# Two heads' attention scores in 64-row tiles of TensorE, with the maxima matmuls interleaved between the scores

**Profiler page.** The page is one execution under the profiler, slowest core; times in us unless marked ns, Lnnn a source line. Parts: engine busy times, 40 slices in busy tenths (PEclk is TensorE's granted clock), DMA queues, the critical chain, the costliest instruction groups (busy, mean ns, idle before and its releaser), DMA issues.

```text
span 846.2 us, 13658 instructions
## 1 busy us (share of the span) xinstructions
PE 799.0 (94%) x4400; PEld 250.3 (30%) x4400; DVE 684.6 (81%) x803; ACT 602.6 (71%) x1128; POOL 140.8 (17%) x115
## 2 busy tenths in 40 slices
PE   4679999999999999999999999999999999999994
PEld 2222222222222333322222333332222222222222
DVE  5898888888888977888888887888888888888657
ACT  4357677777777676677777777677777777777791
POOL 3390000000001138260000134660000200000000
PEclk9699999999999999999999999999999999999997
DMA  3423111111002110041112210133111201110020
GB/s 92 167 94 120 36 36 36 31 31 34 23 27 81 43 36 27 19 177 36 36 36 64 61 30 10 36 103 116 31 33 34 78 27 35 36 36 26 27 73 25
DMA packets 30101, 44.48 MB, mean 53 GB/s; under 512 B 6088, under 2 KB 14312, under 8 KB 30052
## 3 DMA queue, kind: packets, MB, share of 16 engines
q1 hardware_dynamic: 26132, 30.79, 12.4%
q0 software_dynamic: 3920, 13.04, 4.5%
HBM read 24.89 MB, written 16.11 MB: 48 GB/s over the span
## 4 chain that ended last, share of the span: by engine, by line
PE 82%; DVE 9%; ACT 5%; issue 2%; DMA 1%; POOL 0%; SPq 0%; ACTq 0%; DVEq 0%
PE PV L517 28%; PE ST L504 26%; PE MX L460 22%; DVE NM L787 4%; ACT PT L652 3%; ACT E L667 2%; PE XB L560 1%; DVE RDEN L1005 1%; PE XB L491 1%; PE ST L557 1%; DVE stats L867 1%; PE XB L565 1%; PE XB L578 1%; PE XB L585 1%; DVE Z L1026 0%
## 5 line engine op out<-in xcount | busy, mean ns | idle before, releaser
L787 DVE TENSOR_REDUCE NM<-MX 128x1 f32<-128x1024 f32 x512 | 601.8, 1218 | 124.4 <-PE MX L460 121.2
L652 ACT ACTIVATE PT<-ST 128x512 f32<-128x512 f32 x1002 | 545.2, 597 | 198.1 <-PE ST L504 196.1
L504 PE MATMUL ST<-STQ,STK 128*128 128x512 bf16 x1002 | 315.5, 384 | 1.3 <-ACT PT L652 0.9
L460 PE MATMUL MX<-MXK,MXQ 128*128 128x512 bf16 x1024 | 269.1, 384 | 14.4 <-DVE NM L787 7.9
L517 PE MATMUL PV<-PT,VR 128*9 128x512 f32 x2048 | 267.7, 594 | 6.5 <-ACT E L667 6.5
L504 PEld LDWEIGHTS ST<-STQ,STK 128*128 128x128 bf16 x1002 | 82.2, 97 | 295.5 <-ACT PT L652 243.7
L460 PEld LDWEIGHTS MX<-MXK,MXQ 128*128 128x128 bf16 x1024 | 99.0, 98 | 142.5 <-DVE NM L787 21.4
L1115 POOL DMA_DIRECT2D ON<-head_sums x6 | 3.3, 549 | 364.7 <-DMA head_sums<-E 195.0
L517 PEld LDWEIGHTS PV<-PT,VR 128*9 128x9 f32 x2048 | 31.3, 88 | 68.0 <-issue 66.4
L1084 POOL TENSOR_TENSOR RN<-N,half_neg 128x64 f32<-128x64 f32 x4 | 42.2, 10562 | 35.5 <-ACT N L704 35.5
L667 ACT COPY E<-PV 128x512 f32<-128x512 f32 x32 | 19.0, 592 | 1.4 <-PE PV L517 1.4
(11 more groups left out here) (139 smaller groups left out, 270.1 us busy)
## 6 DMA issues: line engine op xcount, KB each, us to landing
STQ<-q_parts SPq DMA_DIRECT2D x64, 96.0 KB
STK<-k_parts SPq DMA_DIRECT2D x64, 96.0 KB
MXQ<-q_parts SPq DMA_DIRECT2D x62, 48.0 KB
MXK<-k_parts SPq DMA_DIRECT2D x62, 48.0 KB
VR<-VA SPq DMA_DIRECT2D x32, 72.0 KB
q_parts<-QB POOLq DMA_DIRECT2D x9, 256.0 KB, 3.2
q_parts<-QB POOLq DMA_DIRECT2D x3, 768.0 KB, 6.4
k_parts<-KB POOLq DMA_DIRECT2D x9, 256.0 KB, 4.0
```

The source lines that it names most:

```text
L460: last = nc.tensor.matmul(MX[:, hh, here], MXQ[:, u, hh, qt * 128:(qt + 1) * 128], MXK[:, u, here], start=True, stop=True)
L504: nc.tensor.matmul(score_bank(p, s, j), STK[:, u, s * 128:(s + 1) * 128], STQ[:, u, hh, half * HALF:(half + 1) * HALF], start=True, stop=T ...
L652: nc.scalar.activation(PT[:, s % 2, j, :], score_bank(p, s, j), ACT.Exp)\
L787: nc.vector.tensor_reduce(NM[:, u, c:c + 1], MX[:, hh, :], AX.X, ALU.max, negate=True)\
```

**Timings so far.**

| what | value |
|---|---|
| time, median of 3 runs | 848.58 us (847.98 to 851.92) |
| profiled execution, span from first to last instruction | 846.2 us |
| TensorE busy | 799.0 us (94%) |
| VectorE busy | 684.6 us (81%) |
| ScalarE busy | 602.6 us (71%) |
| mean granted TensorE clock, share of full speed | 0.984 |

**Computes.**

```python
# layer 1; layer 2 has the same core with other queries and a gate behind it
q = (x @ Wq.T + bq).reshape(b, s, 16, 8)      # b = 2, s = 1024
k = (x @ Wk.T + bk).reshape(b, s, 16, 8)
v = (x @ Wv.T + bv).reshape(b, s, 16, 8)
w = jnp.einsum('bshd,bzhd->bhsz', q, k) / jnp.sqrt(8.)
w = jax.nn.softmax(w, axis=-1)
vw = jnp.einsum('bhsz,bzhd->bshd', w, v)
```

**Patch.** Queries are no longer laid out with zeros for the other head: each head's queries and keys lie in 64 rows of one tile (rows 0 to 63 and 64 to 127), and each score or maxima matmul reads only its own head's rows (50 for scores, 24 for maxima). The maxima read the first 24 rows of the same tiles as the scores, so the separate tiles MXQ and MXK and their loads are gone, and the tiles have three buffers, loaded two pairs ahead. The value products read VA in place instead of a copy of it (VR). The order on TensorE becomes: two maxima matmuls of head 0, scores 0 and 1 (heads 1 and 0), two maxima matmuls of head 1, scores 2 and 3 (heads 0 and 1), the value products. The loops over pairs are unrolled.

```diff
+HEAD_ROWS = 64
+BUFS = 3
+SCORE_HEADS = (1, 0, 0, 1)
...
-        STQ = sb("STQ", [128, 2, 2, S], BF16)
-        STK = sb("STK", [128, 2, S], BF16)
-        MXQ = sb("MXQ", [128, 2, 2, S], BF16)
-        MXK = sb("MXK", [128, 2, S], BF16)
-        VR = sb("VR", [128, 2, VPAIR])
+        STQ = sb("STQ", [128, BUFS, S], BF16)
+        STK = sb("STK", [128, BUFS, S], BF16)
...
+            def maxima(pm, qt, hh):
...
+                rows = slice(HEAD_ROWS * hh, HEAD_ROWS * hh + MROWS)
+                wait(pe, mx_taken, 2 * TILES * pm + 2 * qt + hh - 1)
+                for kh in range(2):
+                    here = slice(kh * HALF, (kh + 1) * HALF)
+                    last = nc.tensor.matmul(MX[:, hh, here], STQ[rows, u, qt * 128:(qt + 1) * 128],
+                                            STK[rows, u, here], start=True, stop=True)
+                last.then_inc(mx_ready, 1)
...
-                    nc.tensor.matmul(score_bank(p, s, j), STK[:, u, s * 128:(s + 1) * 128],
-                                     STQ[:, u, hh, half * HALF:(half + 1) * HALF],
-                                     start=True, stop=True).then_inc(st_ready, 1)
...
+            def scores(p, s, j):
+
+                u, half, hh = p % BUFS, j // 2, SCORE_HEADS[j]
+                rows = slice(HEAD_ROWS * hh, HEAD_ROWS * hh + CROWS + 2)
+                n = 4 * TILES * p + 4 * s + j
+                if not wide(p, s):
+                    wait(pe, exp_done, n - 1)
...
+                nc.tensor.matmul(score_bank(p, s, j), STK[rows, u, s * 128:(s + 1) * 128],
+                                 STQ[rows, u, half * HALF:(half + 1) * HALF],
+                                 start=True, stop=True).then_inc(st_ready, 1)
...
-                    last = nc.tensor.matmul(PV[32 * g:32 * g + VROW, :], VR[:, u, v:v + VROW],
+                    last = nc.tensor.matmul(PV[32 * g:32 * g + VROW, :], VA[:, p, v:v + VROW],
                                             PT[:, s % 2, j, :], start=(s == 0), stop=(s == TILES - 1))
...
-                    scores(p, u, s, 0)
-                    for i, (ahead, qt) in enumerate(due(p, s)):
-                        if i == 1:
-                            scores(p, u, s, 1)
-                        if ahead <= left:
-                            maxima(p + ahead, (u + ahead) % 2, qt, it + (u + ahead) // 2)
-                    if len(due(p, s)) == 1:
-                        scores(p, u, s, 1)
+                    rows = [(p + ahead, qt, hh) for ahead, qt in due(p, s) for hh in range(2) if p + ahead < ALL_PAIRS]
+                    if rows:
+                        maxima(*rows[0])
+                    scores(p, s, 0)
+                    scores(p, s, 1)
+                    for r in rows[1:]:
+                        maxima(*r)
+                    scores(p, s, 2)
+                    scores(p, s, 3)
```

More of the change, by code:

```diff
@@ L91, in at_step @@
 def at_step(work, p, s):
-    return work.get((p, s), []) if isinstance(p, int) else []
+    return work.get((p, s), [])
 def extra_at(p, s):
-    return [EXTRA[p, s]] if isinstance(p, int) and (p, s) in EXTRA else []
+    return [EXTRA[p, s]] if (p, s) in EXTRA else []
 def extras_before(p, s=0):
@@ L105, in last_tile @@
 def last_tile(p, s, turning=False):
-    if not isinstance(p, int):
-        return None
     turned = (p if s >= TURN_STEP and not turning else p - 1, TURN_STEP)
@@ L113, in due @@
 def due(p, s):
-    if not isinstance(p, int) or p not in FIRST_STEPS:
+    if p not in FIRST_STEPS:
         return [(1 + (s + AHEAD) // TILES, (s + AHEAD) % TILES)]
@@ L234, in moe_attention_program @@
         small_ready = sem("small_ready")
-        ld_mx = [sem(f"ld_mx{u}") for u in range(2)]
-        ld_st = [sem(f"ld_st{u}") for u in range(2)]
+        ld_second = sem("ld_second")
+        ld_st = [sem(f"ld_st{u}") for u in range(BUFS)]
         ld_m = [sem(f"ld_m{u}") for u in range(2)]
@@ L265, in moe_attention_program @@
         g_dve, g_act, out_ready, out_stored = sem("g_dve"), sem("g_act"), sem("out_ready"), sem("out_stored")
[L267 to L276, removed]
         def xb_use(p, s):
@@ L285, in wait @@
         def wait(eng, s, value):
-            if not isinstance(value, int) or value > 0:
+            if value > 0:
                 eng.wait_ge(s, value)
@@ L295, in wide @@
         def wide(p, s):
-            return isinstance(p, int) and (p, s) >= (ALL_PAIRS - 2, TURN_STEP)
+            return (p, s) >= (ALL_PAIRS - 2, TURN_STEP)
         def score_bank(p, s, j):
@@ L306, in load_first @@
                     if MAIN_PARTS[kind][c] == part:
-                        rows = slice(64 * hh + DH * c, 64 * hh + DH * (c + 1))
+                        rows = slice(HEAD_ROWS * hh + DH * c, HEAD_ROWS * hh + DH * (c + 1))
                         head = slice(DH * hh, DH * (hh + 1))
-                        to, source = ((MXQ[rows, 0, hh, :], QB[head, part, :]) if kind == "q" else
-                                      (MXK[rows, 0, :], KB[head, 2 - part, :]))
+                        to, source = ((STQ[rows, 0, :], QB[head, part, :]) if kind == "q" else
+                                      (STK[rows, 0, :], KB[head, 2 - part, :]))
                         eng.dma_start(to, source).then_inc(ld_queries if (kind, part) == ("q", 0) else ld_first, 16)
@@ L336, in _, with load, load_shift, store_result @@
                     sp.dma_start(R[:, :], wrow.to_broadcast([128, R_WIDTH])).then_inc(w_loaded, 16)
-            def load_max(p, u):
+            def load(p, done, lo=0, hi=COMBOS):
+                u = p % BUFS
                 for hh in range(2):
[L341 to L354, removed]
+                    rows = slice(HEAD_ROWS * hh + DH * lo, HEAD_ROWS * hh + DH * hi)
+                    heads = slice(DH * (2 * p + hh), DH * (2 * p + hh + 1))
+                    sp.dma_start(STQ[rows, u, :], qc[lo:hi, heads, :]).then_inc(done, 16)
+                    sp.dma_start(STK[rows, u, :], kc[lo:hi, heads, :]).then_inc(done, 16)
+            def load_shift(p):
                 for hh in range(2):
                     for part in range(2):
[L358 to L362, removed]
+                        r = HEAD_ROWS * hh + CROWS + part
+                        sp.dma_start(STQ[r:r + 1, p % BUFS, :], NB[TILES * hh:TILES * (hh + 1), p % 2, part, :])\
+                          .then_inc(ld_m[p % 2], 16)
+            def store_result(p):
                 for hh in range(2):
@@ L365, in store_result, with pair @@
                         g = 2 * hh + qh
[L366 to L374, removed]
-                    sp.wait_ge(evac, p)
[L376 to L380, removed]
+                        sp.dma_start(os_[2 * p + hh:2 * p + hh + 1, qh], E[32 * g:32 * g + VROW, p % 2, :])\
+                          .then_inc(e_store[p % 2], 16)
+            def pair(p):
+                if p + 2 < ALL_PAIRS:
+                    if p > 0:
+                        sp.wait_ge(st_ready, 4 * TILES * p)
+                    if (p + 2) % PAIRS == 0:
+                        g = (p + 2) // PAIRS
+                        sp.wait_ge(main_stored, MAIN * g)
+                        sp.wait_ge(rest_stored, REST * g)
+                    load(p + 2, ld_st[(p + 2) % BUFS])
+                if p > 0:
+                    sp.wait_ge(evac, p)
+                    store_result(p - 1)
+                if p + 1 < ALL_PAIRS:
                     sp.wait_ge(nm_ready, p + 2)
-                    load_shift(1 - u)
-            sp.wait_ge(fill_ready, 2)
+                    load_shift(p + 1)
+            sp.wait_ge(fill_ready, 1)
             for kind, part, there in (("k", 0, k_first), ("q", 1, q_second), ("k", 1, k_second)):
@@ L391, in _ @@
             sp.wait_ge(first_main, MAIN)
-            load_max(1, 1)
-            sp.wait_ge(fill_ready, 4)
+            load(1, ld_second, 0, 3)
             sp.wait_ge(q_third, 1)
@@ L398, in _ @@
             sp.wait_ge(first_rest, REST)
-            sp.wait_ge(v_ready, 2)
-            load_scores(0, 0)
+            load(0, ld_st[0], 3, COMBOS)
+            load(1, ld_st[1], 3, COMBOS)
             sp.wait_ge(nm_ready, 1)
             load_shift(0)
[L403 to L416, removed]
+            for p in range(ALL_PAIRS - 3):
+                pair(p)
             sp.wait_ge(wl_zero, 1)
@@ L423, in _ @@
                                  wmat[head:head + DH, W_COLS["p2"][0]:W_COLS["p2"][1]]).then_inc(wl_loaded, 16)
-            for left in (2, 1, 0):
-                p = ALL_PAIRS - 1 - left
-                pair(p, p % 2, left=left)
+            for p in range(ALL_PAIRS - 3, ALL_PAIRS):
+                pair(p)
             sp.wait_ge(on_ready, SEGMENTS - 1)
@@ L448, in _ @@
         def _(pe):
[L449 to L462, removed]
+            def maxima(pm, qt, hh):
+                u = pm % BUFS
+                if qt == 0 and hh == 0:
+                    if pm == 0:
+                        pe.wait_ge(ld_queries, 4 * 16)
+                        pe.wait_ge(ld_first, 8 * 16)
```

(157 more changed lines are left out.)

**Predicted.** The prediction took a 2.87 us chain of dependences per key step as the bound; one maxima matmul added to it, 0.215 us over some 250 steps, gave 848.6 + 54 = 902 us, range 868 to 958.

**Effect.** Change in run time: +51.4%.

| | before | after |
|---|---|---|
| time, median | 849.31 us (4 runs, 847.98 to 851.92) | 1305.76 us (4 runs, 1284.11 to 1359.73) |
| ratio | | 1.514 (95% interval 1.508 to 1.520) |
| profiled execution | span 846.2 us | 1285.76 us, span 1284.0 us |
| mean granted TensorE clock | 0.984 | 0.624 |

The change made the kernel 51% slower. The four runs after differ by how long TensorE's clock was halved (mean clock 0.563 to 0.626); the ratio compares the two at 0.62.

A forecast was written before the change was run, and what follows sets the result against it.

The forecast's parts named there:

- The step is a chain, not TensorE's throughput: Each middle key step: score to exponential, two exponentials, last score, value products in sequence, 0.43 + 1.08 + 0.38 + 0.98 = 2.87 us.
- The first score overlaps the second maxima matmul: Start of each key step: only one of two moved maxima matmuls lengthens the chain, 0.215 us a step, +54 us overall.
- the case without overlap: Start of each key step: row tiles of unequal height don't overlap, adding 0.43 us, to 3.30 us a step, +107 us overall.
- Loads, values in place and unrolling touch nothing: Omitted loads, values read in place and unrolled loops: none touches the chain of a key step, so no time was assigned.
- The rival, that TensorE's throughput sets the step: Key steps: overlap removes three or four 0.215 us matmuls, step about 2.5 us, kernel about 755 us; faster given 0.12.

**Why the prediction was wrong.**

The prediction said that the kernel would get slower, 902 us (868 to 958), because two maxima matmuls move onto the chain that sets a step. It got slower, but to 1306 us. The direction and the chain were right. What failed first was a condition that was never stated and so stood in the sum at nothing: that TensorE keeps its full clock. What failed besides, by a smaller amount, was the overlap that the prediction leaned to.

**The main cause: TensorE ran at half clock for most of the span.** The mean granted clock fell from 0.984 to 0.624. As its two levels are 1.00 and 0.50 of full speed, that is three quarters of the 1284 us, some 966 us (1284 x 2 x (1 - 0.624)). A step took 5.10 us at half clock and 3.39 at full, so those 966 us hold about 189 steps, each 1.71 us longer: 324 of the 438 us by which the profiled execution grew (an estimate from these rows). The other 114 are about what the longer chain makes by the same rows, 0.52 x 250 = 130 us; the two together overshoot by 16 us, as some of the 966 us lies outside the steps (the clock was 0.59 from 40 to 60 us, before the first of them).

**What takes the clock is the row tiles, above all the maxima's 24 rows, and the order makes it worse.** With the tiles alone, in the old order of matmuls, the mean clock was 0.872 and the time 914.9 us, against 846.6 for the kernel before on the same chip. With the order alone, on full rows, the clock stayed at 0.989 and the time was 946.8. Both together gave 0.624. With the new order, and the maxima on 48 rows instead of 24, the clock was 0.949 and the time 929.5; 33 rows gave 0.933 and 940.3. In the old order, too, 48 rows instead of 24 gave 0.956 and 863.1 us.

**Where the clock fell and rose.** Falls are not peculiar to 24 rows: with 33 and with 48 rows the clock fell at 117 us, right after TensorE had waited 1.09 and then 0.53 us for VectorE. But there it came back in the steps alone, after 38 and 14 us. In the changed kernel it stayed at 0.50 from 49 to 496, from 561 to 772 and from 977 to 1240 us, and each time it rose within 2 us of the start of a matmul of other work on 128 rows (not every such matmul brought it back). The new order on full rows held 1.00 from 64 to 926 us. So the steps on 24 and 50 rows are slow to regain the clock rather than alone in losing it; this is read from where falls and rises lie, and no run tested it by itself.

What the chip counts is open. TensorE's busy share in the profile does not tell it: it was 92% over 10 us at full clock shortly before a fall in the changed kernel, and 80% over a long stretch at full clock with 48 rows. Nor are switches between the tiles of maxima and scores the whole of it, as the fall with 33 rows shows; the value products, on 128 rows, alternate with both in every kernel. Two extra matmuls on full rows in each step left the clock at half until about 503 us; they gave 1188 and 1392 us in two runs, and settle nothing.

The Trainium skill, in "TensorE: Matmul & The Clock Gate", Part 1, says that a hardware block gates the clock between 1.2 and 2.4 GHz by how busy the engine has been. The trace agrees on the two levels (0.50 and 1.00); for the changed kernel the profile shows TensorE 100% busy in long stretches at 0.50, so busy time as the profile shows it is not that measure.

**"The step is a chain, not TensorE's throughput": right.** For the kernel before, the prediction read 0.43 + 1.08 + 0.38 + 0.98 = 2.87 us (score to exponential, two exponentials, last score, value products). With the row tiles alone, in the old order, a step takes 2.86 us at full clock, though pairs of matmuls overlap there: the cheaper matmuls saved nothing. The new order on full rows took 0.44 us more a step, the two maxima matmuls, and 946.8 us, within the 940 to 970 worked out from the chain.

**"The first score overlaps the second maxima matmul": wrong for this change.** The prediction leaned to 0.215 us more a step, one of the two maxima matmuls, and had 0.43 for the case without overlap. In the changed kernel the scores start 0.54 us after the first maxima matmul, 0.44 for two of them on full rows and 0.10 more. With the maxima on 48 or 33 rows the records show maxima and scores of opposite heads side by side, and the step is 3.11 us instead of 3.39. So 24 rows beside 50 do not overlap, and 33 or 48 beside 50 do. The Trainium skill, in "TensorEngine Tiling (Array Packing)", Key Properties, says that a change of the tiling mode drains the engine; the 0.10 us and the missing overlap agree with it, if 24 and 50 rows are of different modes, which the traces do not show. By this term alone the time would have been some 980 us (849 + 0.52 x 250), a little above the range; the clock made the rest.

**"Loads, values in place and unrolling touch nothing": right.** With all of them kept, the old order and the maxima on 48 rows, the kernel took 863.1 us, 1.4% over before, with a step of 2.85 us at full clock and half clock in much of the first 80 us.

**The rival, that TensorE's throughput sets the step and overlap cuts it to 2.5 us (755 us in all)**, failed as the prediction argued: with scores and maxima overlapping in the old order (maxima on 48 rows) a step still took 2.85 us.

**What to carry to other kernels.**

A busy TensorE can be a chain in disguise: add up the terms from one score to the next, see which instructions stand on them, and put work that only fills a wait where the wait is; two maxima matmuls moved out of such a wait cost 0.44 us a step. Before splitting a matmul into row tiles, look at the granted clock as a resource: this kernel had a mean clock of 0.984 on full rows, of which more than half were zeros or unused, and 0.624 on tiles without them in the new order (0.872 in the old one). Where tiles of several matmuls are to overlap, try the same height for them, even at the price of rows that the result does not need (33 instead of 24 rows: a step of 3.11 instead of 3.39 us at full clock, and, mostly by the clock, 940 instead of 1285 us).

**What the runs showed of the hardware.**

- Maxima on 33 or 48 rows and scores on 50, in different row tiles, run side by side: with 48 rows two maxima matmuls ahead of a score delay its exponential by 0.25 us (0.67 instead of 0.42). Maxima on 24 rows and scores on 50 do not: two of them take 0.54 us, where 0.44 is the time of two on full rows; the 0.10 us more is put down to the switch.
- Either level can last, for the same steps: in the changed kernel they run at 1.00 at 960 us and at 0.50 from about 977 us on, and the tiles in the old order stayed at 0.50 from 113 to 273 us and at 1.00 for most of the time from there to the end.
- The profile's busy share of TensorE goes up when the clock goes down (93% at 0.97, 100% at 0.50), so a fuller engine is no sign of more work done.
